# Summing the experts of two FFNs in PSUM, with shares and one-hot masks spread to all partitions

**Trace summary.** One profiled execution on the slowest core, in us unless ns is written; L12 is line 12 of the kernel. 1 busy time (PEld: TensorE's weight loads), 2 busy tenths in 40 slices (PEclk: granted clock), 3 DMA queues, 4 the chain that ended last, 5 costly groups with the idle time before them and its releaser, 6 DMA issues. The chain is left out here.

```text
span 468.6 us, 6167 instructions
## 1 busy us (share of the span) xinstructions
PE 367.2 (78%) x1980; PEld 246.6 (53%) x1980; DVE 340.9 (73%) x945; ACT 198.9 (42%) x435; POOL 133.2 (28%) x135
## 2 busy tenths in 40 slices
PE   3677489869897997985994769797792989997764
PEld 3544258846555575964652434475571446763321
DVE  1458966256889973656889999786589888866675
ACT  2456244128766641347262135895332426224000
POOL 9101920000024999630285374332200000000000
PEclk9999789997999999997898799999595699997899
DMA  8610000000000000000000000000000000000101
GB/s 213 143 50 3 0 1 1 0 2 0 1 0 1 1 2 0 1 1 2 0 0 0 1 1 2 0 1 1 0 2 0 0 1 1 1 1 0 46 1 45
DMA packets 13743, 6.18 MB, mean 13 GB/s; under 512 B 4944, under 2 KB 13456, under 8 KB 13712
## 3 DMA queue, kind: packets, MB, share of 16 engines
q1 hardware_dynamic: 12848, 4.75, 4.0%
q10 hardware_dynamic: 864, 1.05, 0.9%
HBM read 4.74 MB, written 1.05 MB: 12 GB/s over the span
## 5 line engine op out<-in xcount | busy, mean ns | idle before, releaser
L1054 POOL TENSOR_TENSOR t_sb<-g_sb,s_sb 128x512 f32<-128x512 f32 x32 | 49.5, 1549 | 146.1 <-ACT s_sb L856 145.9
L551 PE MATMUL psum<-hT,gup 128*128 128x512 f32 x128 | 64.8, 631 | 10.1 <-DVE g_sb L1308 10.1
L856 ACT ACTIVATE s_sb<-g_sb 128x512 f32<-128x512 f32 x32 | 20.2, 631 | 71.0 <-DVE g_sb L1308 70.9
L1063 POOL TENSOR_TENSOR x_sb<-x_sb,mix_sb 128x512 f32<-128x512 f32 x32 | 42.2, 1320 | 11.2 <-ACT mix_sb L866 10.8
L557 PEld LDWEIGHTS psum<-downg,act_sb 128*128 128x128 f32 x256 | 33.9, 198 | 21.3 <-issue 11.2
L708 PE MATMUL psum<-ewg,hT 128*128 128x512 f32 x64 | 35.5, 679 | 9.0 <-DVE x_sb L1472 9.0
L1472 DVE SCALAR_TENSOR_TENSOR x_sb<-psum,wpad,x_sb 128x128 f32<-128x128 f32 x128 | 35.0, 344 | 9.1 <-PE psum L708 8.7
L483 PE MATMUL psum<-smov,featT 128*128 128x136 f32 x320 | 39.5, 280 | 2.3 <-DVE x_sb L1234 1.5
L1324 DVE SCALAR_TENSOR_TENSOR act_sb<-u_sb,t_sb 128x512 f32<-128x512 f32 x32 | 34.7, 1083 | 8.5 <-POOL t_sb L1054 8.5
L866 ACT ACTIVATE mix_sb<-psum,wpad 128x128 f32<-128x128 f32 x128 | 36.3, 365 | 8.2 <-PE psum L557 7.9
L483 PEld LDWEIGHTS psum<-smov,featT 128*128 128x128 f32 x320 | 38.0, 190 | 3.0 <-issue 2.0
(11 more groups left out here) (196 smaller groups left out, 695.9 us busy)
## 6 DMA issues: line engine op xcount, KB each, us to landing
x_sb<-in_L_attn_x_dram SPq DMA_DIRECT2D x2, 512.0 KB, 8.8
gup<-_L_ffn_gate_up_proj_dram SPq DMA_DIRECT2D x1, 1024.0 KB
out_dram<-x_sb SPq DMA_DIRECT2D x4, 256.0 KB, 2.4
featT<-in_L_wmod_dram ACTq DMA_DIRECT2D x2, 384.0 KB, 4.7
downg<-in_L_ffn_down_proj_dram SPq DMA_DIRECT2D x1, 512.0 KB
ewg<-in_L_ffn_expert_W_dram SPq DMA_DIRECT2D x1, 512.0 KB
wqkv<-in_L_attn_w_kv_dram ACTq DMA_DIRECT2D x1, 128.0 KB, 7.2
wqkv<-in_L_attn_w_q_dram ACTq DMA_DIRECT2D x1, 64.0 KB, 6.9
```

Source lines behind the costliest of these rows:

```text
L551: filled(mm(ps, gup[:, e, c:c + I], hT[:, bcols(b, k)], start=True, stop=True), key)
L1054: gp.tensor_tensor(t_sb[:, i % 2, :], g_sb[:, n % 3, :], s_sb[:, i % 2, :], ALU.mult)\
L1063: gp.tensor_tensor(xs, xs, mix_sb[:, n % 2], ALU.add).then_inc(moe_add, 1)
```

**Timings so far.**

| | us |
|---|---|
| time, median of 3 runs | 473.71 |
| profiled execution: its own time | 470.31 |
| profiled execution: span of the trace | 468.6 |
| TensorE busy | 367.2 (78%) |
| VectorE busy | 340.9 (73%) |
| ScalarE busy | 198.9 (42%) |
| GpSimd busy | 133.2 (28%) |
| of it GpSimd's two operations of stage D (lines 1054, 1063) | 49.5 + 42.2 |
| ScalarE's weighing in stage D (line 866) | 36.3 |
| VectorE's bias and clip, gate half and up half (lines 1308, 1314) | 23.8 + 23.8 |
| mean granted TensorE clock, share of full speed | 0.916 |

**Task.**

```python
# layer 0 FFN
scores = jax.nn.softmax(logits, axis=-1)
topk_vals, topk_idx = jax.lax.top_k(scores, K)          # K = 2 of E = 8
w = zeros((T, E)).at[arange(T)[:, None], topk_idx].set(topk_vals)
gu = einsum('th,ehf->tef', flat, gate_up_proj) + gate_up_bias
gate = jnp.minimum(gu[..., :I], LIMIT)                  # LIMIT = 7.0
up = jnp.clip(gu[..., I:], -LIMIT, LIMIT)
glu = gate * jax.nn.sigmoid(gate * ALPHA)               # ALPHA = 1.702
act = (up + 1.0) * glu
down = einsum('tei,eih->teh', act, down_proj) + down_bias
out = einsum('teh,te->th', down, w)

# layer 1 FFN
onehot = one_hot(argmax(expert_probs), 8)
for e in range(8):
    mask = onehot[..., e:e + 1]
    expert_out = einsum('bsh,hd->bsd', hidden_states * mask, expert_W[e]) + expert_b[e]
    routed = routed + expert_out * mask

x = x + gb * ffn(layernorm(x) * (1 + cb) + sb)          # gb: one factor per sample and column
```

**Modification.** In stage D the share of a token is applied to the activations, ahead of the down matrix. TensorE turns the shares (8 rows), SyncE writes them to DRAM and reads each row back to all 128 partitions by DMA (32 transfers of 128x512 into 4 buffers). ScalarE takes Silu straight from PSUM, VectorE clips and multiplies by the spread share, then by the up half, and TensorE sums all 8 experts of a block in one PSUM bank, with the bias as a first product; one addition per block brings the sum to x_sb. GpSimd has no part in stage D. In stage I TensorE spreads the one-hot rows to all partitions by a product of one pass (type fp32r), VectorE multiplies hT by the mask, and TensorE sums the experts in PSUM. Steps of D and I go block by block, with the experts inside. Building the masks of stage A moves from VectorE to GpSimd, reading the gates from PSUM to ScalarE. TIMES has new numbers, and stage I of sample 0 now stands behind stage D of sample 1. The tiles g_sb, t_sb and mix_sb go.

```diff
+SILU_LIMIT = ALPHA * LIMIT / (1.0 + math.exp(-ALPHA * LIMIT))
 TOPK = 2
+SPREAD = 4
+NACT = 3
...
-TIMES = {("A", 0): (-43.33, 14.83), ("B", 0): (63.81, 77.21), ("C", 0): (23.44, 46.91), ("D", 0): (104.41, 161.81),
-         ("A", 1): (63.3, 119.5), ("B", 1): (138.99, 160.27), ("C", 1): (135.84, 148.8), ("D", 1): (171.66, 243.91),
-         ("E", 0): (162.74, 191.26), ("F", 0): (160.4, 173.75), ("G", 0): (207.61, 259.43), ("H", 0): (210.31, 239.34),
-         ("I", 0): (162.62, 200.61), ("E", 1): (218.52, 223.18), ("F", 1): (230.34, 253.01), ("G", 1): (166.03, 204.44),
-         ("H", 1): (271.9, 305.52), ("I", 1): (198.57, 200.57)}
+TIMES = {("A", 0): (-116.05, 4.02), ("B", 0): (94.57, 113.2), ("C", 0): (-16.12, 12.13), ("D", 0): (148.26, 193.86),
+         ("A", 1): (101.95, 158.47), ("B", 1): (173.27, 198.01), ("C", 1): (172.32, 186.04), ("D", 1): (223.03, 278.05),
+         ("E", 0): (92.15, 106.29), ("F", 0): (182.69, 216.04), ("G", 0): (226.02, 276.5), ("H", 0): (263.35, 298.65),
+         ("I", 0): (233.42, 269.47), ("E", 1): (141.81, 151.86), ("F", 1): (249, 274.68), ("G", 1): (147.27, 172.5),
+         ("H", 1): (134.7, 161.24), ("I", 1): (104.31, 151.49)}
...
+BEFORE["I", 0] += [("D", 1)]
...
-        steps_d = [(k, e) for e in range(E) for k in range(NBLK)]
+        steps_d = [(k, e) for k in range(NBLK) for e in range(E)]
+        NSTEP_D = B * len(steps_d)
...
+            def turn_choice(b):
+                pe.wait_ge(rt_w[1], b + 1)
+                for k in range(NBLK):
+                    transposes([wsh[:, b, k * TPB + t, :] for t in range(TPB)], ("wT", 1, b, k), 0.96, rows=E)
...
+                down_bank = {}
                 def down_step(i, k, e):
+                    if e == 0:
+                        down_bank[k] = take("down", ("down", b, k), (i + E + 1.5) / (len(steps) + 2))
+                        for t in range(TPB):
+                            mm(down_bank[k][:, t * P:(t + 1) * P], wshT[:, b, k, t * P:(t + 1) * P],
+                               dbiasg[:, b, :], start=(t == 0), stop=False, skip_group_check=True)
+                    ps = down_bank[k]
                     pe.wait_ge(moe_act, b * len(steps) + i + 1)
-                    ps = take("down", ("down", b, k, e), (i + 2.5) / (len(steps) + 2))
                     for t in range(TPB):
-                        last = mm(ps[:, t * P:(t + 1) * P], act_sb[:, i % 2, t * P:(t + 1) * P], downg[:, b, e, :],
-                                  start=True, stop=True)
-                    filled(last, ("down", b, k, e))
+                        last = mm(ps[:, t * P:(t + 1) * P], act_sb[:, (b * len(steps) + i) % NACT, t * P:(t + 1) * P], downg[:, b, e, :],
+                                  start=False, stop=(e == E - 1), skip_group_check=True)
+                    if e < E - 1:
+                        last.then_inc(moe_down, 1)
+                    else:
+                        filled(last, ("down", b, k))
...
+            def stage_i(b):
+                steps = steps_d
+                def spread(i, k, e):
+                    ring = ("gate", "up")[i % 2]
+                    ps = take(ring, ("mask", b, k, e), (i + 0.9) / (len(steps) + 1))
+                    filled(mm(ps, ident_r[:, e:e + 1].broadcast_to([E, P]), ohT[:, b, k, :], start=True, stop=True),
+                           ("mask", b, k, e))
+                acc_bank = {}
+                def expert(i, k, e):
+                    if e == 0:
+                        acc_bank[k] = take("down", ("acc", b, k), (i + E + 0.6) / (len(steps) + 1))
+                        for t in range(TPB):
+                            mm(acc_bank[k][:, t * P:(t + 1) * P], ohT[:, b, k, t * P:(t + 1) * P].bitcast(F32),
+                               ebg[:, b, :], start=(t == 0), stop=False, skip_group_check=True)
+                    moved(pe, ("mask", b, k, e))
+                    for t in range(TPB):
+                        last = mm(acc_bank[k][:, t * P:(t + 1) * P],
+                                  act_sb[:, (NSTEP_D + b * len(steps) + i) % NACT, t * P:(t + 1) * P],
+                                  ewg[:, b, e, :], start=False, stop=(e == E - 1), skip_group_check=True)
+                    if e < E - 1:
+                        last.then_inc(ffn_down, 1)
+                    else:
+                        filled(last, ("acc", b, k))
...
-            def experts(b, t, h, until):
-                half = E // 2
-                for u in range(t, t + 2):
-                    key = ("ffn", b, u, h)
-                    ps = take("W", key, until)
-                    filled(mm(ps, hT[:, cols(b, u)], ewg[:, b, h * half:(h + 1) * half, :]
-                              .rearrange("p e d -> p (e d)"), start=True, stop=True), key)
...
-                def sigmoid(i, k, e):
+                for i, (k, e) in enumerate(steps):
+                    yield (i + 0.5) / (len(steps) + 2)
                     n = b * len(steps) + i
+                    if n == 0:
+                        act.wait_ge(guba_ready, 1)
                     if n >= 2:
-                        act.wait_ge(moe_t, n - 1)
-                    moved(act, ("gate", b, k, e))
-                    fn(s_sb[:, i % 2, :], g_sb[:, n % 3, :], ACT.Sigmoid, scale=ALPHA).then_inc(moe_s, 1)
-
-                def weigh(i, k, e):
-                    n = b * len(steps) + i
-                    ps = ready(act, ("down", b, k, e))
-                    if i == 0:
-                        act.wait_ge(rt_w[0], b + 1)
-                    if n >= 2:
-                        act.wait_ge(moe_add, n - 1)
-                    for t in range(TPB):
-                        ins = fn(mix_sb[:, n % 2, t, :], ps[:, t * P:(t + 1) * P], ACT.Copy,
-                                 scale=wpad[:, b, k * TPB + t, e:e + 1])
-                    freed(ins, ("down", b, k, e))
-
-                for i in range(len(steps) + 2):
-                    yield (i + 0.5) / (len(steps) + 2)
-                    if i < len(steps):
-                        sigmoid(i, *steps[i])
-                    if i >= 2:
-                        weigh(i - 2, *steps[i - 2])
+                        act.wait_ge(spread_used, n - 1)
+                    ps = ready(act, ("gate", b, k, e))
+                    freed(fn(s_sb[:, i % 2, :], ps, ACT.Silu, bias=guba[:, e:e + 1], scale=ALPHA),
+                          ("gate", b, k, e))
...
-                def swish(i, k, e):
-                    n = b * len(steps) + i
-                    pool.wait_ge(moe_s, n + 1)
-                    if n >= 2:
-                        pool.wait_ge(moe_act, n - 1)
-                    gp.tensor_tensor(t_sb[:, i % 2, :], g_sb[:, n % 3, :], s_sb[:, i % 2, :], ALU.mult)\
-                        .then_inc(moe_t, 1)
-                def add(i, k, e):
-                    n = b * len(steps) + i
-                    moved(pool, ("down", b, k, e))
-                    if e:
-                        pool.wait_ge(moe_add, n)
-                    xs = x_sb[:, tile_of(b, k * TPB):tile_of(b, (k + 1) * TPB), :]
-                    gp.tensor_tensor(xs, xs, mix_sb[:, n % 2], ALU.add).then_inc(moe_add, 1)
...
-                def gate_up(i, k, e):
+                def upper(i, k, e):
                     n = b * len(steps) + i
-                    key = ("gate", b, k, e)
-                    freed(v.tensor_scalar(g_sb[:, n % 3, :], ready(dve, key), gub[:, 0, e:e + 1], LIMIT, ALU.add,
-                                          ALU.min), key)
-
                     key = ("up", b, k, e)
                     if n >= 2:
                         dve.wait_ge(moe_act, n - 1)
                     freed(v.tensor_scalar(u_sb[:, i % 2, :], ready(dve, key), gub1[:, e:e + 1], LIMIT + 1.0, ALU.add,
                                           ALU.min), key)
 
+                def share(i, k, e):
+                    n = b * len(steps) + i
+                    moved(dve, ("gate", b, k, e))
+                    if n >= NACT:
+                        bb, ii = divmod(n - NACT, len(steps))
+                        down_read(dve, bb, *steps[ii])
+                    dve.wait_ge(spread_in[n % SPREAD], 16 * (n // SPREAD + 1))
+                    v.scalar_tensor_tensor(out=act_sb[:, n % NACT, :], in0=s_sb[:, i % 2, :], scalar=SILU_LIMIT,
+                                           in1=wspread[:, n % SPREAD, :], op0=ALU.min, op1=ALU.mult)\
+                        .then_inc(spread_used, 1)
+
                 def product(i, k, e):
                     n = b * len(steps) + i
                     moved(dve, ("up", b, k, e))
-                    dve.wait_ge(moe_t, n + 1)
-                    if n >= 2:
-                        bb, ii = divmod(n - 2, len(steps))
-                        ready(dve, ("down", bb, *steps[ii]))
-                    v.scalar_tensor_tensor(out=act_sb[:, i % 2, :], in0=u_sb[:, i % 2, :], scalar=1.0 - LIMIT,
-                                           in1=t_sb[:, i % 2, :], op0=ALU.max, op1=ALU.mult).then_inc(moe_act, 1)
```

(186 more changed lines are left out.)

129 lines of the change are left out of this document (55 added, 74 removed).

**Effect.** Run time went up by 2.0%.

The changed kernel took 483.12 us (median of 4 runs, 482.69 to 484.96), the kernel before 473.78 us. The ratio is 1.020, with a 95% interval of 1.017 to 1.024: 2% slower, where 454 us and 4% faster were forecast.

A forecast was written before the change was run, and what follows sets the result against it. Neither TensorE nor VectorE alone was taken to bound the kernel, each waiting along a chain of small steps. TensorE's 387 us busy plus 65 idle gave 452 us of span, 454 us of time, 8 in 10 between 430 and 480.

The forecast's parts named there:

- GpSimd leaves layer 0's FFN: Stage D: without a GpSimd multiplication beside them, 32 VectorE products save about 32 x 0.40 = 13 us.
- VectorE as a whole: Whole kernel: VectorE's work changes by -13 - 24 + 22 - 35 + 22 = -28 us, to 313 us busy.
- Fewer hops shorten a step of that FFN: Stage D: GpSimd's 1.26 us, ScalarE's weighing and the addition to x_sb per expert leave the chain of a step.
- The transfers of the shares hold up the first steps: Stage D: share transfers, fetched only as buffers come free, delay its first steps; part of the case for about 482 us.
- the way to slower: Whole kernel: TensorE becomes the one limit, with three further costs, about 482 us; slower by over 1% given 0.15.
- Layer 1's FFN costs TensorE 13 us more: Stage I: 32 spreads (13 us) and 128 small products (36 us) replace 35.5 us of TensorE work.
- TensorE's idle time falls from 101 to 65 us: Whole kernel: shorter chains and fewer waits cut TensorE's idle time from 101 to about 65 us, called the weakest term.
- Four waits: Waits for VectorE and GpSimd in the profile before, 8.5, 9.0, 9.1 and 4.2 us, should mostly go.
- At the end of the kernel, where layer 1's FFN has little beside it, its cost is paid in full: Kernel end, stage I: the added 13 us of TensorE work is paid in full; part of the case for about 482 us.
- The new agenda blocks elsewhere: Order of the work: the new agenda causes blocking at other places; part of the case for about 482 us.

**Why the prediction was wrong.**

The prediction said 454 us, 4% faster; it is 483.1, 2% slower. The main cause of the outcome: layer 1's FFN spreads its masks with products that use 8 of the array's 128 rows. Around them the weight loads start late, and among them TensorE stays at 1.2 GHz for 24 and 21 us of the tail although it shows busy nearly all the while. With 128 rows in these products, 120 of them zeros, and nothing else changed, the kernel took 462.0 us, 21 us less and 2.2% faster than before.

Point by point:

- *GpSimd leaves layer 0's FFN, so that VectorE's products there fall from 1.08 to 0.68 us.* Right: 0.680 us over 32 of them. VectorE as a whole fell from 340.9 to 293.9 us, where 313 was forecast. The page "SBUF — State Buffer" of the Trainium skill (section "SBUF: two separate sides") says that a VectorE operation with two SBUF inputs and a GpSimd operation that reads SBUF shut each other out of a shared port pair for a whole instruction; the trace agrees, with 1.68 us beside a GpSimd operation and 0.68 without.
- *Fewer hops shorten a step of that FFN.* The sign was right, the size too large. With everything changed but layer 1's FFN the kernel took 466.7 us, 8 us less than before, although GpSimd gave up 92 us of work in layer 0's FFN and ScalarE 36. TensorE's work did not shrink (372.3 us, 367.2 before), and its idle time fell only from 101 to 92 us.
- *The transfers of the shares hold up the first steps* (part of the way to slower). Not seen: VectorE's waits ahead of the 32 multiplications by the share sum to 1.4 us, nearly all of it for ScalarE.
- *Layer 1's FFN costs TensorE 13 us more: 32 spreads at 0.40 us and 128 small products at the price of layer 0's in place of 35.5 us.* This is the step that failed. The two took 19.1 + 51.5 = 70.6 us, not 49: 35 us more, not 13. The sum took both prices from rows at or near full clock and had no term for the clock or for the neighbours of an eight-row product. A spread took 0.49 us at full clock and 0.79 at half, 0.603 on average; its 8 rows do not show in its own time, which was 0.48 us at full clock with 128 rows. Eight records of small products took 1.16 us behind an eight-row spread at full clock, 1.05 behind a 128-row one, and 2.08 at half clock, where some 15 of the 32 steps ran.
- *TensorE's idle time falls from 101 to 65 us.* This term missed too: it fell to 480.9 - 403.2 = 78 us. Of the span, 481 us where 452 were forecast, 16 us more lie in TensorE's busy time (403 for 387) and 13 in its idle time. Four waits were named as the ones to go, 8.5, 9.0, 9.1 and 4.2 us, but only the 9.0 and the 4.2 were idle times of TensorE; the 8.5 and the 9.1 were VectorE's own, the 9.1 nearly all for TensorE. Even with 128-row spreads TensorE was busy for 379.1 us, less than forecast, and idle for 81.1. The forecast called this its weakest term.
- *At the end of the kernel, where layer 1's FFN has little beside it, its cost is paid in full* (part of the way to slower). The place was right. From layer 1's last output product of the attention the changed kernel needed 84 us, with everything but this FFN changed 67 us, and with 128-row spreads 62 us. The tail of the kernel before, 52 us, held less of this FFN. In its last 24 us, with TensorE busy for 13.21 of them, the granted clock was 0.99.
- *The new agenda blocks elsewhere* (part of the way to slower). Not shown: with the old agenda the changed kernel took 511.1 us, so the new one is the better of the two for it.

The way to slower was put at about 482 us, and 483.1 were measured. That is in part luck: of its parts the transfers did not come, the agenda was not shown to block, and the clock and the late weight loads, which made the difference of 21 us, were not among them.

What started the falls of the clock: TensorE waits 1.45 us for VectorE at the change of block inside a sample, twice, since the sum has one bank. With a second bank the fall at 457 us did not come and the kernel took 470.3 us; the one at 417 us came all the same, with no idle time, in a stretch of eight-row biases and the routing's small products.

The profile's busy time did not tell the clock here: 24.00 of 24 us were busy at a granted clock of 0.51, and in the kernel before 13.21 of 24 us at 0.99. The page "TensorE: Matmul & The Clock Gate" of the Trainium skill (section "What's actually happening") says that the clock is set by how busy TensorE has been, with half rate as the default.

The next weights were loaded 0.42 us behind the start of an eight-row spread and 0.20 us behind that of a 128-row one. The page "TensorEngine Tiling (Array Packing)" of the Trainium skill (section "Key Properties") says that a change of the tiling mode drains TensorE. The late loads would agree with that, but no run here shows whether an eight-row product between 128-row ones is such a change.

Two things stay open. First, whether the clock stays down because few rows work or because of the gaps in the weight loads around each spread: both went with the 128 rows, and a run with a number of rows in between was not made. Second, how the 21 us divide. As an estimate from the traces, some 10 steps fewer at half clock, at 2.73 - 1.52 = 1.21 us each, are worth 12 us, and the shorter steps (1.13 us for 1.52 at full clock, 2.15 for 2.73 at half) the other 9.

**What to carry to other kernels.**

Price a TensorE product with few rows by the step around it, and not only by its own time: here the product took 0.49 us with 8 rows and 0.48 with 128, but the step 1.52 and 1.13 us. Where such a product stands between full ones, try padding it with zero rows; here that was worth 21 us. Work moved onto TensorE is paid at the clock that the new mix of work gets, so look at the granted clock of the stretch where it will run. It need not be paid in full: with 128 rows the new form of layer 1's FFN kept TensorE busy for 7 us more than the old one (379.1 for 372.3) and the kernel was 5 us faster, since TensorE waited 11 us less. Before waits are added up as time to be won, see whose waits they are. When a sum in PSUM has one bank, look at what the change of block does to the clock and not only at its own idle time.

**What the runs showed of the hardware.**

- Padding a product from 8 to 128 rows with zeros left its own time at full clock as it was (0.49 and 0.48 us) and shortened the step around it, from 1.52 to 1.13 us at full clock and from 2.73 to 2.15 us at half. Its mean fell from 0.603 to 0.522 us because more of it ran at full clock.
- TensorE stayed at half clock for 24 us with 24.00 us busy, and in the last 24 us of the kernel before it was at a granted clock of 0.99 with 13.21 us busy. The busy time alone did not tell the clock.
- With eight-row spreads in every step the clock came back at 440 us, behind 5 us without an eight-row product; with 128-row spreads it came back after 4 and 7 us in the midst of the steps. Eight-row steps also ran at full clock, 1.52 us each, from 443 to 455 us: they did not bring the fall by themselves.
- The falls at 416 and 457 us came behind 1.45 us of idle time and eight-row biases. The idle time ahead of those biases sums to 3.0 us in the whole kernel; the run with a second bank, which takes it away, was 13 us faster.
